# Batch 1's value projection ahead of its queries, and late input rows, a context and step 0's stacks behind the transfer of the first maxima

## What was changed

`project_values(0)` (batch 1's values) moves ahead of `queries(-1)` and `a_scores(-1, 0)` on TensorE. SyncE's step 0 begins with a wait for the first transfer of maxima, so that context 4 and the stacks of batch 2 are issued behind it. Of the one load of input row tiles 6 to 15, tiles 6 and 7 stay where they were; tiles 8 to 15 (1024 KB), with a semaphore of their own, and the two copies into the spare row are issued behind step 0's stacks. VectorE waits for the new semaphore in `next_stats(1)`.

```diff
+    x4_loaded = sem("x4_loaded")
...
             def step(s):
                 to = (s + 2) % BUFS
+                if s == 0:
+                    sp.wait_ge(max_stacked, 16)
                 if s + 4 < B:
                     sp.wait_ge(cT_lo_ready, s + 3)
                     load_context(s + 4)
...
                     for row in (stack_queries, stack_keys) if s == 0 else (stack_keys, stack_queries):
                         row(s, to)
+                if s == 0:
+                    sp.dma_start(x_all[:, 8:, :], x_tiles[:, 8:, :]).then_inc(x4_loaded, 16)
+                    sp.dma_start(xn_rows[0:1, 0:D], bo.rearrange("(a n) -> a n", a=1)).then_inc(spare_row, 16)
+                    sp.dma_start(xn_rows[0:1, D:D + TOPK], bo[0:TOPK].rearrange("(a n) -> a n", a=1)).then_inc(spare_row, 16)
...
             step(-2)
             step(-1)
-            sp.dma_start(x_all[:, 6:, :], x_tiles[:, 6:, :]).then_inc(x_loaded, 16)
-            sp.dma_start(xn_rows[0:1, 0:D], bo.rearrange("(a n) -> a n", a=1)).then_inc(spare_row, 16)
-            sp.dma_start(xn_rows[0:1, D:D + TOPK], bo[0:TOPK].rearrange("(a n) -> a n", a=1)).then_inc(spare_row, 16)
+            sp.dma_start(x_all[:, 6:8, :], x_tiles[:, 6:8, :]).then_inc(x_loaded, 16)
             steps(step)
...
                 if s == 0:
                     dve.wait_ge(x_loaded, 16)
+                if s == 1:
+                    dve.wait_ge(x4_loaded, 16)
                 if s > -2:
                     dve.wait_ge(xn_ready, 2 * (s + 2))
...
             turn_x(-1)
             keys(-1)
+            project_values(0)
             queries(-1)
             a_scores(-1, 0)
-            project_values(0)
             a_scores(-1, 1)
```

## The program it belongs to

```python
# x, ctx: (8, 256, 256); 16 heads of 16; 8 experts, top 2, capacity 512
q = layernorm(x) @ W_q;  k = ctx @ W_k;  v = ctx @ W_v + b_v      # per head
scores = q @ k.T * scale                                          # per batch and head
probs = softmax(where(keep, scores, -inf))                        # strictly causal
x = x + (probs @ v) @ W_o + b_o
x = x + moe(layernorm(x))      # router top 2 of 8, w1/relu/w2 of each expert
```

## Baseline

| what | value |
| --- | --- |
| time, median of 3 (lowest, highest) | 411.27 us (410.89, 412.09) |
| profiled execution, its own time | 412.38 us |
| its span | 410.6 us |
| mean granted TensorE clock | 0.957 |
| PE / DVE / ACT / POOL busy | 89% / 71% / 46% / 52% |
| 20 to 38 us: PE / DVE busy, clock | 13.29 / 12.25 us, 0.91 |
| 38 to 50 us: PE / DVE busy, clock | 10.94 / 10.45 us, 1.00 |
| 50 to 60 us: PE / DVE busy, clock | 9.56 / 6.76 us, 1.00 |
| 60 to 75 us: PE / DVE busy, clock | 14.93 / 12.12 us, 1.00 |

### Profiler output for the unedited kernel

The page is one execution under the profiler, slowest core; times in us unless marked ns, Lnnn a source line. Parts: engine busy times, 40 slices in busy tenths (PEclk is TensorE's granted clock), DMA queues, the critical chain, the costliest instruction groups (busy, mean ns, idle before and its releaser), DMA issues.

```text
span 410.6 us, 8263 instructions
## 1 busy us (share of the span) xinstructions
PE 364.0 (89%) x3046; PEld 313.0 (76%) x3046; DVE 293.4 (71%) x660; ACT 189.4 (46%) x264; POOL 214.1 (52%) x309
## 2 busy tenths in 40 slices
PE   3796899999999999984339999999999999999991
PEld 3675587878787877673318899999898899989891
DVE  6676977878787777868834696767777786776840
ACT  4422557474757465675116244262636244262400
POOL 8758877676768472453374037081634527050633
PEclk9989999999999999998558999999999999999997
DMA  8775625252616155226137028091745628040322
GB/s 220 221 204 166 185 64 144 91 148 89 172 36 167 43 148 177 67 91 170 51 84 277 2 64 253 12 278 39 229 89 162 160 66 244 20 55 2 39 29 36
DMA packets 38333, 49.16 MB, mean 120 GB/s; under 512 B 7155, under 2 KB 34197, under 8 KB 37269
## 3 DMA queue, kind: packets, MB, share of 16 engines
q1 hardware_dynamic: 29652, 34.93, 28.7%
q0 software_dynamic: 6144, 8.33, 10.8%
q10 hardware_dynamic: 2496, 5.38, 4.1%
HBM read 27.60 MB, written 8.41 MB: 88 GB/s over the span
## 4 chain that ended last, share of the span: by engine, by line
PE 46%; DMA 1%; POOL 1%; issue 1%; DVE 1%; POOLq 0%; ACT 0%; DVEq 0%
PE ps L2007 22%; PE ps L2019 19%; PE ps L2030 3%; PE ps L1990 2%; DMA Xg<-xn_rows,gather_idx 1%; POOL Xg L1839 1%; POOLq L1809 0%; DVE XT_lo L1977 0%; ACT XT_hi L1898 0%; DVE Yb L1960 0%; DVE Y L1962 0%; POOLq L1854 0%; DVEq L44 0%; POOLq L44 0%; POOLq L272 0%
## 5 line engine op out<-in xcount | busy, mean ns | idle before, releaser
L1854 POOL DMA_INDIRECT out_dram<-Y,scatter_idx x32 | 51.3, 1603 | 105.3 <-DVE Y L1971 89.9
L1889 ACT ACTIVATE hr<-ps,b_sb 128x512 f32<-128x512 f32 x64 | 43.2, 686 | 99.0 <-PE ps L2007 63.1
L902 DVE TENSOR_REDUCE nm<-ps 128x2 f32<-128x512 f32 (+1 forms) x96 | 62.6, 682 | 16.3 <-PE ps L1282 15.7
L2019 PE MATMUL ps<-w_hi,h_hi 128*128 128x256 f32 x224 | 63.2, 282 | 0.0
L2019 PE MATMUL ps<-w_lo,h_hi 128*128 128x256 f32 x224 | 62.6, 279 | 0.0
L2019 PE MATMUL ps<-w_hi,h_lo 128*128 128x256 f32 x224 | 62.5, 279 | 0.0
L1946 DVE CAST h_hi<-hr 128x512 fp32r<-128x512 f32 x60 | 27.2, 454 | 39.4 <-ACT hr L1889 39.3
L2007 PE MATMUL ps<-XT_hi,w_hi 128*128 128x512 f32 x128 | 51.2, 400 | 1.1 <-DVE XT_lo L1977 1.1
L2007 PE MATMUL ps<-XT_hi,w_lo 128*128 128x512 f32 x128 | 51.0, 398 | 0.0
L2007 PE MATMUL ps<-XT_lo,w_hi 128*128 128x512 f32 x128 | 50.9, 398 | 0.0
L2019 PEld LDWEIGHTS ps<-w_hi,h_hi 128*128 128x128 f32 x224 | 42.1, 188 | 1.6
(11 more groups left out here) (272 smaller groups left out, 902.0 us busy)
## 6 DMA issues: line engine op xcount, KB each, us to landing
raw<-in_L_ffn_w_dram SPq DMA_DIRECT2D x12, 1024.0 KB, 8.2
raw<-in_L_ffn_w_dram ACTq DMA_DIRECT2D x4, 1024.0 KB, 5.6
c_sb<-in_ctx_dram SPq DMA_DIRECT2D x8, 256.0 KB, 3.6
out_dram<-x_all SPq DMA_DIRECT2D x8, 256.0 KB, 3.1
xn_rows<-x2n SPq DMA_DIRECT2D x7, 256.0 KB, 3.3
x_all<-in_x_dram SPq DMA_DIRECT2D x1, 1280.0 KB, 6.5
w_lo<-k_h SPq DMA_DIRECT2D x9, 128.0 KB, 2.9
w_hi<-q_h SPq DMA_DIRECT2D x9, 128.0 KB, 2.5
```

Of the source, the lines that this page charges most:

```text
L902: dve.tensor_reduce(nm[:, tile, h:h + count], max_bank[u % 2].rearrange("p (h j) -> p h j", h=count), AX_X, ALU.max, negate=True).then_inc ...
L1854: pool.indirect_dma_start(out_rows[:, :], bass.IndirectOffsetOnAxis(ap=scatter_idx[:, ST * e + j:ST * e + j + 1], axis=0), Y[q][:, j, :], ...
L1889: act.activation(hr[c % 2][:, :], h_bank[c % 4], ACT.Relu, bias=b1_sb[q][:, c:c + 1]).then_inc(hr_ready, 1)
L2019: last = pe.matmul(y_bank[j // 2][:, (j % 2) * D:(j % 2 + 1) * D], a[c % 4][:, j * P:(j + 1) * P], w[q][:, c, :], start=(c == 0 and n == 0 ...
```

## A guess before measuring

After TensorE's second turn of step 1, which waits for the value bias behind the late rows, TensorE is nearly always busy, so the delay stays and the 2.7 us gain is swallowed: 411.27 + 1.8 + 0.3 = 413.4 us, range 410.4 to 415.4.

## Measured

The kernel now needs 1.8% more time.

| | before | changed |
| --- | --- | --- |
| time, median (lowest, highest) | 411.68 us (410.89, 412.13), 4 runs | 419.81 us (417.58, 421.44), 4 runs |
| ratio, 95% interval | | 1.018 [1.0151, 1.0209] |
| profiled execution, its time and span | 412.38 us, 410.6 us | 417.58 us, 415.8 us |
| mean granted TensorE clock, all runs | 0.959 (19 runs beside the experiments) | 0.942 (4 runs) |

The change costs 8.1 us by the medians (their quotient is 1.020; the ratio in the table, 1.018, is a little lower).

What follows compares the result with a forecast made beforehand.

Steps and rivals of the forecast that it cites:

- The late rows: Start of step 1: rows 8 to 15 land at 53.9, so batch 2's value bias starts at 55.0 instead of 53.18, 1.8 us later.
- the middle between that and a start behind the last key stack: Landing of rows 8 to 15: 53.9 us, between 51.6 at the earliest and 56.1 if streamed only after the last key stack.
- A further 0.3 us for the clock: TensorE idles over 4 us in step 1; a granted clock of 0.8 was seen after the wait at 20.46, so 0.3 us added.
- A gain of 2.7 us ahead of the late load: Up to step 0's end: about 1.7 us from the moved projection, 1.0 us from the shorter wait at 37.98; then swallowed whole.
- the three terms: The 2.7 us gain up to step 0's end, the 1.8 us delay of the value bias, and 0.3 us for TensorE's clock.
- The strongest way to the other side: Start of step 1: load lands at 51.6, statistics end at 52.7, time 410.8 us; chance of faster 0.12.

## Afterwards

### Why the prediction was wrong

**The main cause.** The changed kernel takes 8.1 us more than before (ratio 1.018), and 6.5 of them come from issuing 1024 KB of input rows behind step 0's stacks: with that load alone put back in its old place the kernel took 413.3 us instead of 419.8. The other 1.6 us are left with the two other moves, and by the ratio of that kernel to the one before (1.0019 [0.9989, 1.0049]) they may be nothing. VectorE needs rows 8 and 9 as its first work in step 1. In the trace it waited 7.37 us for them, and TensorE, which needs the value bias that follows, stood idle for 4.58 us, and TensorE's clock fell to half speed for about 7 us behind that wait.

The late load has a second way to cost time, which shows once the first is gone. With rows 8 and 9 loaded early and only 768 KB late, the kernel still took 416.8 us: the late bytes fill the DMA engines when the second maxima (those that step 1's exponentials need) are sent, that 16 KB transfer took 5.5 us from issue to TensorE's start, and the clock fell again. With those 768 KB held back until it had landed, the kernel took 413.5 us, although they were later than ever. In the changed kernel itself this second delay is hidden: the second maxima were sent at 48.05 us, and the scores that need them began at 57.22 without waiting for them. So the 3.3 us between 416.8 and 413.5 are not a part of the 6.5 us; they are what is left to lose when only rows 8 and 9 are early. (The intervals of 419.8 and 416.8 us overlap, 1.0151 to 1.0209 and 1.0099 to 1.0165; that of 413.5 us, 0.9973 to 1.0038, is clear of both.)

**Point by point.**

- The late rows were to delay batch 2's value bias (the first thing that TensorE's second turn of step 1 waits for) to 55.0 us: right in mechanism and nearly in size. The load was issued at 46.72 (46.35 forecast), VectorE began on its rows at 54.58 (53.9 forecast), and the bias started at 55.60. TensorE's second turn slipped by 2.32 us, where 1.8 was said. That it came so close is in part luck: the load was to take 5.2 us, by its size, and took 7.8, and the forecast had taken the middle between that and a start behind the last key stack.
- A further 0.3 us for the clock: mis-sized by a factor of eight. In the trace the clock was at 0.50 from about 54.6 to 61.4 us, and the way from the value bias to the rest of the next keys took 12.03 us instead of 9.60. With the wait filled by matmuls that compute nothing, the clock stayed at 1.00 and the same way took 9.55 us. So the fall cost 2.4 us, as much as the net delay that the wait itself had left. By the medians the filled kernel was 2.0 us faster (417.8 us), with overlapping intervals. The Trainium skill (TensorE: Matmul & The Clock Gate, section HAM oscillation) describes such a case, a loop whose matmuls start at the lower clock behind each wait for a DMA; the trace agrees, with 1.12 us for the four transposes behind the wait against 0.60 before.
- A gain of 2.7 us ahead of the late load, from the moved projection and the shorter wait for the first maxima's transfer: the step that failed most. In the profiled execution it was all there (the transfer released TensorE at 34.74 instead of 37.98, and VectorE had the second maxima 2.8 us earlier, at 46.47 instead of 49.29). On average it was not: with the projection moved alone the kernel took 413.4 us, slower than before (1.0031 [1.0006, 1.0055]), and with projection and the wait for the first maxima 413.3 us (1.0019 [0.9989, 1.0049]). Instead of -2.7 us the term is about +1. The forecast read one trace, and took for granted that the stretch the projection leaves keeps its clock and its neighbours. The wait for the first maxima was never run without the moved projection, so what it is worth alone is not shown.
- Together the three terms missed by about 0.6, 2.1 and 3.7 us, an estimate from different runs, against the 6.0 us by which the loss (8.1) was larger than the forecast one (2.1).
- Where that gain went: in four of the seven traces with the moved projection the mean clock from 20 to 38 us is 0.63 to 0.81, against 0.91 before (0.81 with the projection moved alone). In these four the first maxima are sent 0.6 to 1.7 us later than before (34.64 to 35.69 us against 34.01), while in the changed kernel's own trace they were sent 1.8 us earlier (32.20). Two things go together there. TensorE waits between the units of scores that find the maxima, and the clock falls among them. And GpSimd's operations follow an earlier statistic and moved up, VectorE's last splits of the maxima (into their bf16 parts) moved up less or not at all, and so they ran side by side: with the projection moved alone the second split took 1.20 us instead of 0.19. TensorE then waits 2.3 to 3.3 us for the split maxima instead of 1.2, and the clock is at half speed once more behind that wait, until 38 to 41 us. The collision is in these four and in a fifth. How much of the average each part makes was not separated.
- Why the clock falls among the units in some executions is not shown. In two of the seven traces (the changed kernel's own, and that with the load back in its old place) it was low only from 20 to 24 us and full behind that, as in the kernel before, though the projection no longer stands there. With matmuls that compute nothing in the gaps the clock was 1.00 and its mean over all runs went from 0.950 to 0.962; the kernel took 411.8 us instead of 413.3, which the overlapping intervals leave open.
- The strongest way to the other side was a load that lands at its earliest, 51.6 us: it did not; it landed at about 54.5.
- Not in the forecast at all: that late bytes hold up a small transfer on another queue. The forecast looked only for who waits for the moved load. The Trainium skill (DMA: Bandwidth & Descriptors, section Issuing engines are not separate DMA queues) says that DMAs of all issuing engines end on the same 16 DMA engines and interleave. The trace agrees: with 768 KB late the DMA share was 0.97 to 1.17 in each microsecond from 50 to 56 us, around the transfer, and the 16 KB took 5.5 us; with those 768 KB held back the share fell to 0.24 from 54 us on, and the 16 KB took at most 3.6 us.

### What to carry to other kernels

- A load that is moved back can cost not only whoever waits for it, but also each small transfer on the critical path that is issued while its bytes stream, whatever its queue. Put it behind the last of these: 768 KB were free behind the second maxima and cost 3.3 us ahead of them. One of the two costs can hide the other, so taking one away need not bring back what it seemed to cost.
- A new wait of some microseconds on TensorE must be priced with the clock behind it. Here 2.3 us of net delay brought another 2.4 us.
- Before moving dense work into an idle gap, look at what is left where it stood, and at which other engine moves up with it. And when one trace shows a gain that the median doesn't, compare the mean granted clock of all runs: here it was 0.959 before, 0.952 with the projection moved alone and 0.950 with the load in its old place.

### What the runs showed of the hardware

- The place where the clock falls differs between executions of nearly the same program: with the moved projection it was low at 21 to 24 us in two of the kernels (0.79 from 20 to 28, 1.00 from 28 to 38), and at 28 to 31 and 35 to 38 us in another (0.98, then 0.67). The times spread more in two kernels, from 409.11 to 415.79 us with the whole load in place and from 408.25 to 415.2 us with the rest behind the second maxima, than in the kernel before (410.06 to 414.12 us) or with the projection moved alone (411.07 to 414.81 us).
- The splits of the first maxima, operations of VectorE on 128x32 elements, took 0.18 to 0.21 us alone and up to 1.2 us beside a GpSimd operation with two SBUF inputs. Each slow one ended 0.04 to 0.05 us after the GpSimd operation beside which it had started, so what it loses is what that one has left to run: with the projection moved alone the two ended at 32.58 and 33.81 us, the GpSimd operations at 32.54 and 33.76. The Trainium skill (GPSIMD Engine Reference, section Key points) says that GpSimd shares its SBUF interfaces with VectorE and contends with its instructions that are in a 2-port performance mode or have two SBUF inputs. The second split has two such inputs and agrees; the first, a cast with one input, took 1.02 to 1.09 us in two of the traces, and no trace shows in which mode it ran.
- A 16 KB transfer took 2.5 us from issue to release with almost nothing else in flight (32.20 to 34.74 in the changed kernel, DMA share 0.05 or less), 4.0 us with a context's load issued beside it (34.01 to 37.98 in the kernel before), up to 3.6 us beside key stacks and weights (51.98 to 55.59 with the rest held back), and 5.5 us with 768 KB more, issued 2.2 us ahead of it (52.19 to 57.68).
